# Cross-attention on one core: the input's half-precision parts are made in SBUF and turned by a DMA

## The chip, the cores and the metric

The kernel runs on one core of one Trainium2 chip. The metric is the device time of one execution in microseconds (us). A core has five engines that run their own instruction streams and wait for each other through semaphores: TensorE (PE), VectorE (DVE), ScalarE (ACT), GpSimd (POOL) and SyncE (SP), which here issues all DMAs. SBUF is the on-chip memory, PSUM the accumulator memory into which PE writes; DMAs move data between HBM and SBUF or inside SBUF.

## The reference

The input x has 2 batches of 2048 rows of 640 columns; the context has 154 rows of 1024 per batch, of which 150 are text and 4 are image tokens. With 20 heads of 32 columns:

```python
q = heads(hidden_states @ W_q)
k_t = heads(text_ehs @ W_k);  v_t = heads(text_ehs @ W_v)
probs_t = softmax(einsum('bhsd,bhtd->bhst', q, k_t) * attn_scale)
text_out = einsum('bhst,bhtd->bhsd', probs_t, v_t)
attn_scores = einsum('bhsd,bhnd->bhsn', q, heads(ip_ehs @ W_k_ip)) * attn_scale
qsem = _l2norm(einsum('bhst,bte->bhse', probs_t, text_ehs))
sem = einsum('bhse,bne->bhsn', qsem, _l2norm(ip_ehs))
probs_ip = softmax(attn_scores + SEM_SCALE * sem) * spatial_mask[None, None, :, None]
ip_out = einsum('bhsn,bhnd->bhsd', probs_ip, heads(ip_ehs @ W_v_ip))
out = (text_out + ip_out) @ W_out + b_out + hidden_states
```

## The kernel before

The rows of x are cut into 32 tiles of 128. A prologue prepares the context's tables and the split weights; then a loop runs over the tiles. Each tile has five groups of four heads (g = 0 to 4), and the work is software-pipelined by hand: while a tile's groups are scored, PE makes the queries of a later tile and the output product of an earlier one. Every engine's stream is written out in program order, nothing reorders it, and semaphores (`wait_ge`, `then_inc`) tie the streams together.

Numbers are kept exact enough by splitting each float32 operand into a high and a low float16 part, so a product takes three passes (high-high, high-low, low-high).

The input's way in the loop, for tile n+2 during tile n:
- ACT sums the squares of a row (`row_squares`, L610) in group 1;
- POOL makes the inverse norm and scales the rows (`unit_rows`, L434, L439, L444) into `x_hat` in group 2;
- PE turns `x_hat` in five 128x128 transposes into PSUM (`transpose_x`, L1173) late in group 3;
- ACT copies the high half out of PSUM (`x_high`, L603) and DVE makes the low half (`x_low`, L764), both at the head of group 4;
- PE multiplies with W_q (`queries`, L1185): 60 matmuls in group 4 and 15 in the next tile's group 0;
- ACT and DVE split the queries, and SP restacks them with 16 DMAs (`stack_queries`, L378).

Per group: PE makes scores (L1197); DVE takes the maximum (L925) and scales it (L760); ACT takes exponentials (L709); PE turns the main part of them (L1256); POOL splits the remaining columns (`split_rest`, L501, L502, L505), and PE turns these too (L1263) before ACT copies them (L603). PE multiplies with the table (L1240, L1247), DVE forms dot products (L941), and ACT copies the statistics (L603, 128x148).

POOL also scales the text part (`text_part`, L484) in group 2, adds the bias to the residual (`residual`, L490) in group 1 and takes two powers (`norm_inverse`, L476) in groups 3 and 4. DVE's tail of the previous tile, at the end of group 4 (`tail_b`, `tail_c`, L970 to L995), waits for both powers.

## Time and profile before

| | us |
|---|---|
| median of three runs | 891.6 |
| lowest and highest | 890.7, 892.49 |
| span of the profiled execution | 890.8 |
| PE busy | 773.2 (87%) |
| DVE busy | 756.5 (85%) |
| ACT busy | 585.0 (66%) |
| POOL busy | 474.6 (53%) |

The span is the time from the first to the last instruction of the profiled execution, which lies among the three runs. Busy time counts the computing instructions of an engine. Instructions overlap a little in a row of the timeline, since a group's time runs from the first start to the last end. A profile's "granted clock" is TensorE's clock as a share of full speed, 1.00 or 0.50 (2.4 or 1.2 GHz); over this execution it is 0.975 on average.

### The profile page before, as it was taken

How to read it: one execution, taken by the hardware profiler on the slowest of the kernel's cores; microseconds unless marked ns; L12 is line 12 of the kernel's file. 1: busy time of each engine (PE TensorE's matmuls, PEld its weight loads, DVE VectorE, ACT ScalarE, POOL GpSimd, SP SyncE). 2: the span in 40 equal slices, each digit the busy share in tenths (PEclk: the TensorE clock that was granted, in tenths of full speed). 3: DMA queues.
4: the chain of work that ended last, by engine and by line, in shares of the span. 5: the costliest groups of instructions: out<-in, count | busy, mean ns of one | idle time of the engine just before them, and what ended most of it. 6: DMA issues, size and time to landing. Idle time of an engine off the chain costs nothing.

```text
span 890.8 us, 25667 instructions
## 1 busy us (share of the span) xinstructions
PE 773.2 (87%) x8509; PEld 656.0 (74%) x8509; DVE 756.5 (85%) x2583; ACT 585.0 (66%) x1593; POOL 474.6 (53%) x734
## 2 busy tenths in 40 slices
PE   5996747899999999999999999999999999999785
PEld 3664547787877788878888887778787877788663
DVE  5538957999999999999999999999999999999872
ACT  1122858677777777777777777777777777777640
POOL 1211035565656666656666666656565656666552
PEclk9997969999999999999999999999999999999987
DMA  8473121222222222222222222222222222222100
GB/s 326 163 187 119 31 75 31 61 76 73 71 69 71 70 70 70 70 70 74 74 76 75 76 75 75 61 59 60 72 74 72 71 69 71 70 70 56 54 31 30
DMA packets 49892, 70.10 MB, mean 79 GB/s; under 512 B 15320, under 2 KB 31720, under 8 KB 49840
## 3 DMA queue, kind: packets, MB, share of 16 engines
q1 hardware_dynamic: 49840, 69.45, 26.2%
q8 instruction: 28, 0.46, 0.2%
q14 instruction: 24, 0.20, 0.1%
HBM read 36.41 MB, written 10.49 MB: 53 GB/s over the span
## 4 chain that ended last, share of the span: by engine, by line
PE 57%; DVE 17%; ACT 6%; issue 5%; SPq 1%; DMA 0%; POOL 0%; DVEq 0%; ACTq 0%; POOLq 0%
PE ps L1185 14%; PE ps L1221 11%; PE ps L1240 11%; DVE area L760 6%; PE ps L1197 6%; DVE area L925 6%; ACT area L709 5%; PE ps L1256 4%; DVE area L1002 3%; PE ps L1209 2%; PE ps L1247 2%; PE ps L1223 2%; PE ps L1173 2%; PE ps L1263 1%; SPq L378 1%
## 5 line engine op out<-in xcount | busy, mean ns | idle before, releaser
L603 ACT ACTIVATE area<-ps 128x512 f16<-128x512 f32 (+7 forms) x624 | 273.6, 462 | 149.3 <-PE ps L1256 45.0
L709 ACT ACTIVATE area<-ps,area,row_c 128x150 f32<-128x150 f32 x640 | 256.3, 484 | 49.5 <-DVE area L760 47.6
L1240 PE MATMUL ps<-t_main,area 128*128 128x187 f16 x1920 | 202.5, 246 | 3.5 <-ACT area L603 2.8
L1221 PE MATMUL ps<-wo_hl,area 128*128 128x320 f16 x960 | 163.8, 305 | 44.8 <-DVE area L1002 44.8
L501 POOL TENSOR_TENSOR area<-area,p_up 128x128 f32<-128x128 f32 x160 | 63.9, 400 | 248.4 <-ACT area L709 237.4
L1240 PEld LDWEIGHTS ps<-t_main,area 128*128 128x128 f16 x1920 | 156.5, 98 | 17.4 <-issue 11.4
L941 DVE CUSTOM_DVE_ANT_0 area<-ps,area 128x150 f32<-128x150 f32 x640 | 160.7, 305 | 9.3 <-PE ps L1247 9.2
L925 DVE TENSOR_REDUCE area<-ps 128x4 f32<-128x600 f32 x160 | 125.1, 782 | 45.9 <-PE ps L1197 38.8
L764 DVE SCALAR_TENSOR_TENSOR area<-ps,area 128x512 f16<-128x512 f32 (+2 forms) x256 | 158.4, 649 | 2.1 <-ACT area L603 1.5
L1221 PEld LDWEIGHTS ps<-wo_hl,area 128*128 128x128 f16 x960 | 91.6, 99 | 82.6 <-DVE area L1002 50.3
L1185 PE MATMUL ps<-area,wq_hl 128*128 128x128 f16 x2400 | 146.1, 220 | 3.2 <-DVE area L764 3.2
L1185 PEld LDWEIGHTS ps<-area,wq_hl 128*128 128x128 f16 x2400 | 138.4, 99 | 7.9 <-issue 3.9
L476 POOL TENSOR_TENSOR area<-area,minus_half 128x10 f32<-128x10 f32 x64 | 125.1, 1955 | 8.0 <-DVE area L962 8.0
L760 DVE TENSOR_SCALAR area<-area,row_c 128x4 f32<-128x4 f32 x160 | 99.3, 621 | 5.7
L1197 PE MATMUL ps<-k_tab,area 128*128 128x154 f16 x640 | 69.4, 231 | 33.8 <-ACT area L709 19.4
L1256 PE MATMUL ps<-ident,area 128*128 128x128 f32 x640 | 96.8, 274 | 0.5 <-issue 0.5
L1197 PEld LDWEIGHTS ps<-k_tab,area 128*128 128x128 f16 x640 | 47.1, 97 | 53.6 <-issue 50.9
L1247 PE MATMUL ps<-t_rest,area 128*128 128x118 f16 x640 | 86.3, 217 | 0.0
L505 POOL TENSOR_TENSOR area<-area 128x128 f16<-128x128 f32 x160 | 68.5, 428 | 22.9
L1256 PEld LDWEIGHTS ps<-ident,area 128*128 128x128 f32 x640 | 68.7, 142 | 0.6 <-issue 0.6
L502 POOL TENSOR_TENSOR area<-area,p_up 128x128 f16<-128x128 f32 x160 | 63.9, 399 | 0.0
L1223 PE MATMUL ps<-wv_hl,area 128*128 128x320 f16 x192 | 58.3, 303 | 0.0
(110 smaller groups left out, 962.6 us busy)
## 6 DMA issues: line engine op xcount, KB each, us to landing
area<-area SPq DMA_DIRECT2D x512, 40.0 KB, 1.9
x_in<-in_x SPq DMA_DIRECT2D x32, 320.0 KB, 3.0
area<-in_x SPq DMA_DIRECT2D x32, 320.0 KB, 3.3
out<-area SPq DMA_DIRECT2D x32, 320.0 KB, 2.3
area<-in_L_xattn_W_k SPq DMA_DIRECT2D x2, 1280.0 KB, 10.3
area<-in_L_xattn_W_v SPq DMA_DIRECT2D x1, 2560.0 KB, 17.8
area<-in_L_xattn_W_k_ip SPq DMA_DIRECT2D x1, 2560.0 KB, 10.6
area<-in_L_xattn_W_v_ip SPq DMA_DIRECT2D x1, 2560.0 KB, 9.9
```

The costliest lines, as they stand in the source:

```text
L476: nc.gpsimd.tensor_tensor(n_inv[:, heads], n_sq[:, heads], minus_half[:, heads], ALU.pow).then_inc(ninv_ready, 1)
L603: return nc.scalar.activation(o, i, ACT.Copy, scale=scale)
L709: last = nc.scalar.activation(e[:, g, j, :], src, ACT.Exp, bias=s_bias[:, par, j:j + 1], scale=row_c[:, u:u + 1])
L760: return nc.vector.tensor_scalar(o, i, s1, s2, op0, op1 or ALU.mult)
L764: return nc.vector.scalar_tensor_tensor(out=o, in0=i, scalar=f, in1=high, op0=ALU.mult, op1=ALU.subtract)
L925: nc.vector.tensor_reduce(s_max[:, par, :].rearrange("p (b h) -> p b h", b=2), src[:, :, :, 0:T], axis=AX_X, op=ALU.max).then_inc(max_read ...
L941: last = nc.vector.tensor_tensor_reduce(out=e[:, g, j, :], in0=ps[:, BANK_N + j // 2, lo:lo + T], in1=e[:, g, j, :], scale=1.0, scalar=0.0 ...
L1185: last = nc.tensor.matmul(ps_m[:, k * P:(k + 1) * P], wq_hl[:, w_part, c, k * P:(k + 1) * P], xT[:, x_part, c, :], start=(first and k in ( ...
L1197: last = nc.tensor.matmul(ps[:, BANK_B + j // 2, (j % 2) * TA:(j % 2 + 1) * TA], q_stack[:, u, j, g * P:(g + 1) * P], k_tab[:, j, b, g, :] ...
L1221: nc.tensor.matmul(dst, oT[:, o_part, c, :], wo_hl[:, w_part, c, cols], start=((o_part, w_part) == PASSES[0] and c == 0), stop=False)
L1240: nc.tensor.matmul(ps[:, BANK_N + pr, hh * W:(hh + 1) * W], eT[:, par, e_part, j * P:(j + 1) * P], t_main[:, t_part, b, g * HG + j, :], st ...
L1256: last = nc.tensor.transpose(ps[:, BANK_T, j * P:(j + 1) * P], e[:, g, j, TR:T], ident[:])
```

## The change

The two halves are made before the turn. POOL still scales the rows; ACT copies `x_hat` to float16 in SBUF (`x_hl`, high part); POOL subtracts to get the low part (`x_low` is now POOL's); and SP issues one DMA that transposes both halves, ten blocks of 128x128, from `x_hl` to `xT` (`transpose_x` is now SP's). PE, ACT's PSUM copy and DVE's low part drop out of that way. The factor 2^10 moves into the row norm, and DVE divides it out in the scores' factor.

```diff
+        x_hl = sb("x_hl", [P, 2, C], F16)
+        xT = sb("xT", [P, 2, CC, P], F16)
...
+            def transpose_x(n):
+
+                sp.wait_ge(x_lo, n + 1)
+                if not before(n, 1):
+                    sp.wait_ge(q_psum[1], n)
+                sp.sem_inc(xT_go, 1)
+                sp.dma_start_transpose(xT[:].rearrange("p a c s -> p (a c) s"),
+                                       x_hl[:].rearrange("p a c -> p (a c)")).then_inc(ld_xT, 16)
+
             inputs_read(sp)
+            transpose_x(0)
             stack_queries(0, 0)
+            transpose_x(1)
             stack_queries(1, 1)
...
                     if not (known(n) and n + 1 >= NT):
                         stack_queries(n + 1, 1 - u)
+                if loads_ahead(n):
+                    transpose_x(n + 2)
...
                 if not before(n, 1):
-                    pool.wait_ge(xT_psum, n)
+                    pool.wait_ge(x_lo, n)
...
+            def x_low(n):
+
+                pool.wait_ge(x_hi, n + 1)
+                nc.gpsimd.tensor_tensor(x_hl[:, LO], x_hat, x_hl[:, HI], ALU.subtract).then_inc(x_lo, 1)
...
                     if g == 2 and loads_ahead(n):
                         unit_rows(n + 2, u)
+                        x_low(n + 2)
                     if g == 2 and not before(n, 1):
                         text_part(n - 1, 1 - u)
...
-                nc.scalar.activation(x_junk, x_in[:, u, :], ACT.Square, accum_out=x_sq[:, u:u + 1]
+                nc.scalar.activation(x_junk, x_in[:, u, :], ACT.Square, scale=X_UP ** -1, accum_out=x_sq[:, u:u + 1]
...
             def x_high(n):
-                act.wait_ge(xT_psum, n + 1)
+                act.wait_ge(xhat_ready, n + 1)
                 if not before(n, 1):
-                    act.wait_ge(q_psum[1], n)
-                copy(xT[:, HI], ps_m[:, 0:C].rearrange("p (c s) -> p c s", c=CC), X_UP
-                     ).then_inc(xT_hi, 1)
+                    act.wait_ge(ld_xT, 16 * n)
+                copy(x_hl[:, HI], x_hat).then_inc(x_hi, 1)
...
-                    if g == 4 and loads_ahead(n):
-                        x_high(n + 2)
                     e_high(i, par)
...
+                    if g == 2 and loads_ahead(n):
+                        x_high(n + 2)
...
-                    if g == 4 and loads_ahead(n):
-                        x_low(n + 2)
                     e_low(i, par)
...
                 if 0 in chunks:
-                    pe.wait_ge(xT_lo, n + 1)
+                    pe.wait_ge(ld_xT, 16 * (n + 1))
...
-                        transpose_x(n + 2)
                     if g == 4 and loads_ahead(n):
                         queries(n + 2, range(4))
```

POOL in tile 1, group 2 and the start of group 3, before: the norm and row scaling (L434 to L444), the text scaling (L484), split 3 (L501 to L505) and the first power (L476).

```order
L434 TENSOR_TENSOR x_sqg<-x_sq,tiny 128x1 [waits xsq_ready]
L439 TENSOR_TENSOR x_rn<-x_sqg,minus_half 128x1 [waits rown_ready,xsq_guard]
L444 TENSOR_TENSOR area<-x_in,x_rn 128x640 [waits xT_psum,xrn_ready]
L484 TENSOR_TENSOR area<-area 128x640 [waits z_ready]
L501 TENSOR_TENSOR area<-area,p_up 128x128 [waits rT_psum,e_ready]
L502 TENSOR_TENSOR area<-area,p_up 128x2x64
L505 TENSOR_TENSOR area<-area 128x2x64 [waits rest_hi,rest_scaled]
L476 TENSOR_TENSOR area<-area,minus_half 128x10 [waits nsq_ready]
```

The same place on POOL in the changed kernel, whose lines are numbered anew (L459 is the row scaling, L506 the text scaling, L523 to L527 split 3, L498 the power).

```order
L449 TENSOR_TENSOR x_sqg<-x_sq,tiny 128x1 [waits xsq_ready]
L454 TENSOR_TENSOR x_rn<-x_sqg,minus_half 128x1 [waits rown_ready,xsq_guard]
L459 TENSOR_TENSOR area<-x_in,x_rn 128x640 [waits x_lo,xrn_ready]
L465 TENSOR_TENSOR x_hl<-area,x_hl 128x640 [waits x_hi]
L506 TENSOR_TENSOR area<-area 128x640 [waits z_ready]
L523 TENSOR_TENSOR area<-area,p_up 128x128 [waits rT_psum,e_ready]
L524 TENSOR_TENSOR area<-area,p_up 128x2x64
L527 TENSOR_TENSOR area<-area 128x2x64 [waits rest_hi,rest_scaled]
L498 TENSOR_TENSOR area<-area,minus_half 128x10 [waits nsq_ready]
```

The low part (L465) stands between the row scaling and the text scaling and waits for ACT's `x_hi`.

ACT in tile 0 from the end of group 2 to the head of group 4, before: the copies of the rest and of the statistics (L603, 128x256 and 128x148), the high part of the exponentials (128x512), those of the next group (L709), and the input's high part (128x640).

```order
L603 ACTIVATE area<-ps 128x256 [waits rT_psum]
L603 ACTIVATE area<-ps 128x148 [waits dots]
L603 ACTIVATE area<-ps 128x512 [waits prod,eT_psum]
L603 ACTIVATE area<-ps,row_ip 128x16 [waits max_ready]
L709 ACTIVATE area<-ps,area,row_c 128x150 [waits bias_ready]
L709 ACTIVATE area<-ps,area,row_c 128x150 x3
L603 ACTIVATE area<-ps 128x256 [waits rT_psum]
L603 ACTIVATE area<-ps 128x148 [waits dots]
L603 ACTIVATE area<-ps 128x640 [waits q_psum_4,xT_psum]
L603 ACTIVATE area<-ps 128x512 [waits prod,eT_psum]
```

The same place on ACT in the changed kernel, where the copies are line L624.

```order
L624 ACTIVATE area<-ps 128x256 [waits rT_psum]
L624 ACTIVATE area<-ps 128x148 [waits dots]
L624 ACTIVATE x_hl<-area 128x640 [waits ld_xT,xhat_ready]
L624 ACTIVATE area<-ps 128x512 [waits prod,eT_psum]
L624 ACTIVATE area<-ps,row_ip 128x16 [waits max_ready]
L729 ACTIVATE area<-ps,area,row_c 128x150 [waits bias_ready]
L729 ACTIVATE area<-ps,area,row_c 128x150 x3
L624 ACTIVATE area<-ps 128x256 [waits rT_psum]
L624 ACTIVATE area<-ps 128x148 [waits dots]
L624 ACTIVATE area<-ps 128x512 [waits prod,eT_psum]
```

The input's high part moved from the head of group 4 to the end of group 2, behind the copy of the statistics, and reads SBUF in place of PSUM.

## Rows read from the trace of the kernel before

**Rows 1.** One line, POOL's row scaling, from 280 to 460 us.
```profile
L444 POOL TENSOR_TENSOR area<-x_in,x_rn x8: 1252/1253/1253, 290.0 to 454.1; 128x640 f32<-128x640 f32 x8
```
**Rows 2.** Windows: window, length; busy of PE, PEld, DVE, ACT, POOL; clock, DMA.
```profile
396.00:419.38 23.38, 21.36 (x249) 18.42 (x246) 21.31 (x76) 17.07 (x47) 14.48 (x22) 1.00 0.24 70
```
**Rows 3.** Chain that ended last, 396 to 450 us: start, us, what.
```profile
413.75 0.69 PE ps L1173 x5
...
416.64 3.46 PE ps L1185 x60
```
**Rows 4.** Timeline of POOL: start, us, instruction, idle before it.
```profile
401.60 1.53 POOL L490 TENSOR_TENSOR area<-area,bias_sb 128x640 f32<-128x640 f32 x1
...
407.73 1.25 POOL L444 TENSOR_TENSOR area<-x_in,x_rn 128x640 f32<-128x640 f32 x1 [0.16 <-POOL x_rn L439]
408.94 1.28 POOL L484 TENSOR_TENSOR area<-area 128x640 f32<-128x640 f32 x1
410.69 0.40 POOL L501 TENSOR_TENSOR area<-area,p_up 128x128 f32<-128x128 f32 x1 [0.48 <-ACT area L709]
...
411.98 1.96 POOL L476 TENSOR_TENSOR area<-area,minus_half 128x10 f32<-128x10 f32 x1
413.97 0.40 POOL L501 TENSOR_TENSOR area<-area,p_up 128x128 f32<-128x128 f32 x1
...
415.26 1.95 POOL L476 TENSOR_TENSOR area<-area,minus_half 128x10 f32<-128x10 f32 x1
```
**Rows 5.** Timeline of ACT around 411 us, and the squares' line by form.
```profile
410.50 0.82 ACT L603 ACTIVATE area<-ps 128x256 f16<-128x256 f16 x2
411.66 0.60 ACT L603 ACTIVATE area<-ps 128x512 f16<-128x512 f32 x1 [0.35 <-PE ps L1256]
...
L610 ACT ACTIVATE area<-x_in 128x640 f32<-128x640 f32 x29 | 21.1, 729 | 0.0
```
**Rows 6.** Timeline of DVE over a tile, and the old low part by form.
```profile
397.33 0.78 DVE L925 TENSOR_REDUCE area<-ps 128x4 f32<-128x600 f32 x1 [0.29 <-issue]
...
407.82 1.19 DVE L760 TENSOR_SCALAR area<-area,row_c 128x4 f32<-128x4 f32 x1
...
412.05 0.23 DVE L760 TENSOR_SCALAR area<-area,row_c 128x4 f32<-128x4 f32 x1
...
417.96 0.35 DVE L970 TENSOR_TENSOR area<-area 128x80 f32<-128x80 f32 x1
...
420.71 0.78 DVE L925 TENSOR_REDUCE area<-ps 128x4 f32<-128x600 f32 x1
...
L764 DVE SCALAR_TENSOR_TENSOR area<-ps,area 128x640 f16<-128x640 f32 x28 | 22.9, 819 | 0.0
```
**Rows 7.** Timeline of PE, transposes of group 3's rest to group 4's.
```profile
413.48 0.27 PE L1263 MATMUL ps<-ident,area 128*128 128x128 f16 x2
...
416.37 0.28 PE L1263 MATMUL ps<-ident,area 128*128 128x128 f16 x2
```
**Rows 8.** DMA issues: count, KB each, median us to landing.
```profile
x_in<-in_x SPq DMA_DIRECT2D x32, 320.0 KB, 3.0
...
area<-in_L_xattn_W_v SPq DMA_DIRECT2D x1, 2560.0 KB, 17.8
```
**Rows 9.** Windows late in the span, then PE in the prologue (timeline).
```profile
858.50:861.80 3.30, 0.85 (x6) 0.64 (x6) 2.86 (x13) 1.03 (x3) 0.46 (x1) 0.97 0.01 2
861.80:865.20 3.40, 2.71 (x18) 2.48 (x19) 1.41 (x4) 0.99 (x2) 0.00 (x0) 0.50 0.01 2
...
79.73 6.07 PE L1185 MATMUL ps<-area,wq_hl 128*128 128x128 f16 x75 [2.84 <-DVE area L764]
...
97.02 4.35 PE L1185 MATMUL ps<-area,wq_hl 128*128 128x128 f16 x75
...
115.19 0.67 PE L1197 MATMUL ps<-k_tab,area 128*128 128x154 f16 x4 [9.36 <-DVE wv_hl L764]
```
**Rows 10.** Timeline of SP's queue, stacking of the first queries.
```profile
90.53 10.96 SPq L378 DMA_DIRECT2D area<-area  x16
```

More of the change, by code:

```diff
@@ L115, in xattn_program @@
         mx = sb("mx", [P, 16])
-        AREA = 29200
+        AREA = 28384
         area = sb("area", [P, AREA])
@@ L161, in xattn_program @@
         x_junk = part(P, C)
-        xT = part(P, 2, CC, P, dt=F16)
         q_hl = part(P, 2, CC * P, dt=F16)
@@ L201, in xattn_program @@
         (N_CTX, N_WK, N_WKI, N_WV, N_WVI, N_WQ, N_WO, M0) = range(8)
+        X_UP, Q_DOWN, P_UP = 2.0 ** 10, 2.0 ** -8, 2.0 ** 14
         def F(k):
@@ L227, in xattn_program @@
             sem(n) for n in ("xsq_ready", "xsq_guard", "xrn_ready", "xhat_ready", "rown_ready", "rowc_ready"))
-        xT_psum, xT_hi, xT_lo = (sem(n) for n in ("xT_psum", "xT_hi", "xT_lo"))
+        x_hi, x_lo, ld_xT, xT_go = (sem(n) for n in ("x_hi", "x_lo", "ld_xT", "xT_go"))
         q_psum, q_hi, q_lo = ([sem(n + "_0123"), sem(n + "_4")] for n in ("q_psum", "q_hi", "q_lo"))
@@ L260, in job_at @@
             return [k for k, j in enumerate(jobs) if j[0] == kind]
-        BESIDE = {job_at("kip_part")[0]: ("x", 0), job_at("kip")[0]: ("q", 0), job_at("g_rest")[0]: ("x", 1),
-                  job_at("wv")[0]: ("q", 1)}
+        BESIDE = {job_at("kip")[0]: 0, job_at("wv")[0]: 1}
         def inputs_read(eng):
@@ L386, in _ @@
                 if loads_ahead(n):
-                    sp.wait_ge(xhat_ready, n + 1)
+                    sp.wait_ge(x_lo, n + 1)
                     load_x(n + 2, u)
@@ L465, in _ @@
             across(4, N_WO)
+            x_low(0)
             unit_rows(1, 1)
+            x_low(1)
             across(5, N_WKI)
@@ L596, in xattn_program @@
         Q_COLS = (slice(0, 4 * P), slice(4 * P, C))
-        X_UP, Q_DOWN, P_UP = 2.0 ** 10, 2.0 ** -8, 2.0 ** 14
         @block.scalar
@@ L656, in _ @@
                     last.then_inc(tables_ready, 1)
+                if k == job_at("kip_part")[0]:
+                    x_high(0)
+                    x_high(1)
                 if k in BESIDE:
-                    what, n = BESIDE[k]
-                    if what == "x":
-                        x_high(n)
-                    else:
-                        q_high(n, n, 0)
-                        q_high(n, n, 1)
+                    n = BESIDE[k]
+                    q_high(n, n, 0)
+                    q_high(n, n, 1)
                 if who == "dve":
@@ L835, in factors @@
                     link(ts(F(SCR0), N(N_WQ), N(N_CTX)))
-                    link(ts(F(SCR0), F(SCR0), 2.0 ** -14))
+                    link(ts(F(SCR0), F(SCR0), 2.0 ** -14 * X_UP))
                     link(ts(F(C1), F(SCR0), N(N_WK)))
@@ L860, in row_factors @@
                 ts(row_ip[:, u:u + 1], row_n[:, u:u + 1], F(C2)).then_inc(rowc_ready, 1)
-            def x_low(n):
-                dve.wait_ge(xT_hi, n + 1)
-                low_part(xT[:, LO], ps_m[:, 0:C].rearrange("p (c s) -> p c s", c=CC), X_UP, xT[:, HI]
-                         ).then_inc(xT_lo, 1)
             def q_low(n, bank):
@@ L887, in _ @@
                 if k in BESIDE:
-                    what, n = BESIDE[k]
-                    if what == "x":
-                        x_low(n)
-                    else:
-                        q_low(n, 0)
-                        q_low(n, 1)
+                    q_low(BESIDE[k], 0)
+                    q_low(BESIDE[k], 1)
                 if kind == "mask":
@@ L1168, in run_job @@
                 return last
-            def transpose_x(n):
-                pe.wait_ge(xhat_ready, n + 1)
-                for c in range(CC):
-                    last = nc.tensor.transpose(ps_m[:, c * P:(c + 1) * P], x_hat[:, c * P:(c + 1) * P], ident[:])
-                last.then_inc(xT_psum, 1)
             def queries(n, chunks):
                 if 0 in chunks:
-                    pe.wait_ge(xT_lo, n + 1)
+                    pe.wait_ge(ld_xT, 16 * (n + 1))
                 for k in chunks:
@@ L1269, in _ @@
                 if k in BESIDE:
-                    what, n = BESIDE[k]
-                    if what == "x":
-                        if n:
-                            pe.wait_ge(q_lo[0], n)
-                            pe.wait_ge(q_lo[1], n)
-                        transpose_x(n)
-                    else:
-                        pe.wait_ge(wsplit_lo, 1)
-                        queries(n, range(CC))
+                    n = BESIDE[k]
+                    pe.wait_ge(wsplit_lo, 1)
+                    if n:
+                        pe.wait_ge(q_lo[0], n)
+                        pe.wait_ge(q_lo[1], n)
+                    queries(n, range(CC))
                 if k == job_at("kT")[0]:
```

## The prediction

> **What bounds the kernel now.** I read the stage windows first, to see whether one engine is full, then the chain of waits over one tile, then the timelines of the engines that the change touches. One tile of 128 rows takes 23.4 us: the eight starts of the row scaling span 164.1 us in seven tiles [rows 1]. In such a tile TensorE (PE) is busy 21.4 us of 23.38, VectorE (DVE) 21.3, ScalarE (ACT) 17.1 and GpSimd (POOL) 14.5 [rows 2]. PE and DVE hand the path to each other. In the chain [rows 3] the reader sees PE alone from the transposes of the next input (0.69 us) through the 60 query matmuls (3.46 us), with nothing between them but more of PE's work: the slots around the change are PE's. POOL is on no step of the chain, with 8.9 us of each tile free. That share misleads: the order on POOL is fixed, and its small jobs are wanted at given moments.
>
> I name moments in the tile from 397.33 (DVE's maximum of group 1) to 420.71 (the same one tile later) [rows 6]; its period is 23.38 us. "Split g" is POOL's three-instruction split of the exponentials of group g.
>
> **What is removed.** Per tile five PE transposes, 0.69 us on the path [rows 3]; ACT's copy out of PSUM ahead of group 4; DVE's low part, 0.82 us each [rows 6]. DVE's gain lies before the tail that starts at 417.96.
>
> **What is added, up to the transposing DMA.** ACT now makes the high half in group 2, behind the copy of the statistics. Those two copies end at 410.50 + 0.82 = 411.32 [rows 5]. The nearest row for 640 columns from SBUF is 0.73 us [rows 5], so the high half is ready at 412.05. ACT had 0.35 us idle there [rows 5], so the next copy slips by about 0.4 us, which PE does not see.
>
> POOL issues the new low part right behind the row scaling, which ends at 407.73 + 1.25 = 408.98 [rows 4], and there it must wait for ACT until 412.1. Queued behind it are the text scaling, split 3, a power, split 4 and a second power [rows 4]. Before, the text scaling and split 3 ran in just that time. The low part has 640 columns and two full inputs. Nearest are 1.25 us (one input repeated) and 1.53 (two float32 inputs) [rows 4]; the new one is half float16, and I take 1.41 from start to start. Now start to start from the old rows [rows 4]:
> - low part 412.11, text scaling 413.52;
> - text scaling to split: as between the row scaling and the text scaling, 1.21, with 0.03 for its longer run: split 3 starts at 414.76;
> - split to power: 411.98 - 410.69 = 1.29: power at 416.05, which is when split 3 is done; before, 411.98;
> - power to split 4: 1.93: 417.98; split 4 to the second power: 1.29: 419.27; its end 1.95 later: 421.22.
>
> Who waits for that? PE wants split 3 at 413.48 [rows 7], now gets it at 416.1 and stands empty for 2.5 us, against 0.69 us saved. It wanted split 4 at 416.37, after 2.89 us of which 0.69 were the transposes [rows 3, 7]; now that is 2.2 us after 416.1, at 418.3, and it waits until 419.3. Its 3.46 us of queries end at 422.9, and the scores of group 1 would let DVE go on at 423.4. DVE, however, wants both powers for its tail, which started at 417.96 and let the next maximum start at 420.71, 2.75 us later [rows 6]. Now the tail starts at 421.28 and the maximum at 424.03. From there the tile repeats: period 424.03 - 397.33 = 26.70, against 23.38: **+3.3 us per tile**. Nothing gives it back, as all that POOL waits for (the statistics, the high half) follows from that maximum.
>
> Tiles 1 to 29 have this chain: 29 x 3.3 = 96 us. Tile 0 has neither text scaling nor powers: split 3 late by 1.4 us less the 0.69 saved, take 1. The last two tiles load nothing ahead and stay. Bounds per tile: with 1.25 for the low part +3.1, with 1.53 and a contended tail +3.7, so 90 to 107 us.
>
> **POOL against DVE.** DVE's small scaling took 1.19 us beside POOL's row scaling, though 0.23 us where POOL ran a split [rows 6]. At 412.05 such a scaling meets the new low part. If it loses, the exponentials of group 4 come 1.4 us later, at 415.3, still before PE gets split 3 at 416.1: nothing while POOL is late, 0.7 us short of showing.
>
> **The transposing DMA.** It moves 320 KB in one SP instruction, after the 16 stacking DMAs, which SP has behind it by then. The input is ready at 413.5, the queries want it at 419.5, and the tail hides 0.6 us more: 6.6 us are free. Bounds: a plain 320 KB load lands after 3.0 us, the 2560 KB load after 17.8 [rows 8]. No row shows a transposing one. I take the near row with room, 3 to 6 us: hidden. Each us beyond 6.6 costs 1 us in every tile. SP's next output store waits behind it for nothing new.
>
> The skill's opinion, in sentences that the sum doesn't need: the Trainium skill, "VectorE: DVE Perf Modes", section "The three transpose paths", puts a 128x128 DMA transpose at 1309 ns against TensorE's 390 ns and prefers TensorE where PSUM will do. Ten blocks one after another would by that take an estimated 13.1 us, and the sum would be 96 + 29 x 6.5 = 285 us. This trace shows TensorE's side only, 0.69 us for five float32 blocks. The skill's "Advanced Engine Details and Errata", section "X-Bar Transpose (TRN2)", says instead that such DMAs are as fast as regular ones; by that 96 stays 96.
>
> **PE's clock.** Where PE was busy 0.85 us of 3.3, the granted clock fell afterwards to 0.50 for 3.4 us and more [rows 9]; at full tiles it is 1.00. The new hole of 2.5 us, followed by 2.2 us of work and another 1.0 us of hole, is not far from that. At half clock the 75 query matmuls took 6.07 us (part of them) against 4.35 [rows 9], so a fallen clock costs some 1.7 to 2.5 us. None in any tile is 0, all tiles 29 x 2.5 = 73. I take one tile in five, +10.
>
> **Prologue.** The second input's transposing DMA now stands behind the 16 stacking DMAs, 90.53 to 101.5 [rows 10]; it lands near 105, and the second query product, which began at 97.02 [rows 9], comes 8 us later. The old schedule had slack there, as PE idled 9.36 us before the first scores at 115.19 [rows 9]. I take +4, bounds 0 to 10.
>
> Sum: 96 + 1 + 10 + 4 = 111 us on a span of 890.8, so 1002; the median of the runs shown lies 0.8 above the span, so **1003 us**.
>
> **Rivals.**
> 1. The transposing DMA is the wait. If it needs 10 us from issue to landing, between the two loads of [rows 8], each tile gets 3.4 us more: 1003 + 99 = 1102; at the far bound of 17.8 us it is 11.2 x 29 = 325 more, 1328. For it: no row has this operation, and 6.6 us of cover is not much. Against: the plain load of the same size takes 3.0 us. 20%.
> 2. PE's clock falls in nearly every tile: 1003 - 10 + 73 = 1066. For it: the windows of [rows 9]. Against: between the two holes and behind them PE works without a pause, and in today's tiles, which have shorter holes, the clock never left 1.00 [rows 2]. 8%.
> 3. On the other side: POOL's free 8.9 us a tile absorb the low part, and only the savings stay: 30 x 0.69 = 21 us, so 870. It decides where split 3 ends: by 413.5 it is faster, and it is at 416.05 by my count. It would need the high half 2.6 us sooner, but ACT's own order puts it behind statistics that DVE ends at 411. 4%; a result within 0.2% (about what a measurement of this kernel can tell from no change) 1%.
>
> **How the numbers follow.** 67% for the forecast, with its own range 985 to 1035 (bounds of the low part, prologue 0 to 10, clock 0 to 30). The whole range reaches from 970 (DVE tail partly earlier than I count) to 1110, which takes in the second rival and the first one up to 10 us; what is left out is the slow part of the first and all of the third, some 15 in 100. Faster 0.04, same 0.01, slower 0.95.
>
> **What would show it.** In the changed profile POOL sits idle some 3 us ahead of the low part, released by ACT's high half; PE waits ahead of the transposes of the rest for POOL's split; DVE waits ahead of the tail for POOL's power; the period of a tile is 26.7 us. If PE instead waits ahead of the queries for the transposing DMA, the first rival holds; if the clock row shows 0.8 over whole tiles, the second. The forecast is wrong if the split's lateness doesn't reach PE or if the tail's wait is gone.

## The result and the profile after

The changed kernel takes 991.5 us (median of four runs, 990.4 to 992.3) against 892.05 for the kernel before on the same chip: a ratio of 1.111, interval 1.109 to 1.113. The profiled execution took 991.33 us with a span of 989.5, so 98.7 us more span than before. The forecast was 1003.

| | before, us | after, us |
|---|---|---|
| span of the profiled execution | 890.8 | 989.5 |
| period of a tile (starts of the row scaling) | 23.44 | 26.64 |
| first scores of the loop (end of the prologue) | 115.19 | 120.97 |
| granted clock, mean | 0.975 | 0.941 |

The page of the changed kernel: busy time, what ended last by engine, and the groups that the change touches (line, engine, operation, count, busy us and mean ns, idle time ahead of it and what ended most of it).

```profile
PE 785.4 (79%) x8349; PEld 667.2 (67%) x8349; DVE 774.0 (78%) x2551; ACT 590.0 (60%) x1593; POOL 515.8 (52%) x766
...
PE 30%; issue 25%; POOL 20%; DVE 17%; ACT 5%; DMA 1%; SPq 1%; POOLq 0%; DVEq 0%; ACTq 0%
...
L1188 PE MATMUL ps<-xT,wq_hl 128*128 128x128 f16 x2400 | 153.3, 226 | 15.2 <-DMA xT<-x_hl 15.2
...
L1266 PE MATMUL ps<-ident,area 128*128 128x128 f16 x320 | 46.6, 229 | 82.5 <-POOL area L527 82.4
...
L465 POOL TENSOR_TENSOR x_hl<-area,x_hl 128x640 f16<-128x640 f32 x32 | 44.7, 1398 | 99.9 <-ACT x_hl L624 90.0
```

PE is down to 79% of the span, and POOL, on no step of the chain through a tile before, holds 20% of the time. "Issue", time that the chain puts to no releaser, is up from 5% to 25%; in the tile below, 3.0 us of it is POOL's wait ahead of the low part (451.37 to 454.40). The last row points to the cause: POOL stood idle ahead of the new low part for 99.9 us in all, 90.0 of them for ACT's high half. The second half of it shows on PE, which stood idle 82.5 us ahead of the transposes of the rest, for POOL. The mean of the low part, 1.398 us, is near the 1.41 that I had taken.

The row scaling, from 280 to 480 us, stands for the period, as [rows 1] did before: seven tiles in 186.5 us.

```profile
L459 POOL TENSOR_TENSOR area<-x_in,x_rn x8: 1252/1252/1253, 290.0 to 476.5; 128x640 f32<-128x640 f32 x8
```

POOL's timeline in one tile (start, us, instruction, idle before it), the place of [rows 4]:

```profile
450.12 1.25 POOL L459 TENSOR_TENSOR area<-x_in,x_rn 128x640 f32<-128x640 f32 x1 [0.16 <-POOL x_rn L454]
454.40 1.40 POOL L465 TENSOR_TENSOR x_hl<-area,x_hl 128x640 f16<-128x640 f32 x1 [3.04 <-ACT x_hl L624]
455.76 1.27 POOL L506 TENSOR_TENSOR area<-area 128x640 f32<-128x640 f32 x1
456.99 0.40 POOL L523 TENSOR_TENSOR area<-area,p_up 128x128 f32<-128x128 f32 x1
...
458.27 1.96 POOL L498 TENSOR_TENSOR area<-area,minus_half 128x10 f32<-128x10 f32 x1
...
461.48 1.95 POOL L498 TENSOR_TENSOR area<-area,minus_half 128x10 f32<-128x10 f32 x1
```

After the wait of 3.04 us everything on POOL runs without a gap: low part, text scaling (L506), split 3 (L523), power (L498), split 4, power. That is one queue of 9 us that was cut loose by one late operand.

Who waits for it, on PE, ACT's side of the wait, and DVE (the place of [rows 5 to 7]):

```profile
458.37 0.28 PE L1266 MATMUL ps<-ident,area 128*128 128x128 f16 x2 [2.35 <-POOL area L527]
...
461.58 0.28 PE L1266 MATMUL ps<-ident,area 128*128 128x128 f16 x2 [0.73 <-POOL area L527]
461.70 3.51 PE L1188 MATMUL ps<-xT,wq_hl 128*128 128x128 f16 x60
465.05 0.43 PE L1200 MATMUL ps<-k_tab,area 128*128 128x154 f16 x4
...
453.60 0.73 ACT L624 ACTIVATE x_hl<-area 128x640 f16<-128x640 f32 x1
...
454.43 1.39 DVE L780 TENSOR_SCALAR area<-area,row_c 128x4 f32<-128x4 f32 x1
...
463.47 0.43 DVE L981 TENSOR_TENSOR area<-area 128x80 f32<-128x80 f32 x1 [1.53 <-POOL area L498]
...
466.31 0.77 DVE L936 TENSOR_REDUCE area<-ps 128x4 f32<-128x600 f32 x1
```

PE is held twice, 2.35 and 0.73 us. The wait that sets the period is the third: DVE's tail (L981) stands 1.53 us for POOL's second power, and the next maximum (L936) follows 2.84 us after the tail's start. PE's scores, which that maximum reads, end at 465.48, so PE has 0.83 us to spare there.

### The profile page after: what moved, and what is told of

Read it like the earlier page. It is cut to its first block, busy times and chain, and to the rows that moved or that the text cites. A ratio compares the mean times of both kernels' runs of the same rounds, so it can differ in the third digit from the quotient of the medians.

```text
span 989.5 us, 25435 instructions
## 1 busy us (share of the span) xinstructions
PE 785.4 (79%) x8349; PEld 667.2 (67%) x8349; DVE 774.0 (78%) x2551; ACT 590.0 (60%) x1593; POOL 515.8 (52%) x766
## 2 busy tenths in 40 slices
DMA packets 91875, 80.58 MB, mean 81 GB/s; under 512 B 57304, under 2 KB 73704, under 8 KB 91824
## 4 chain that ended last, share of the span: by engine, by line
PE 30%; issue 25%; POOL 20%; DVE 17%; ACT 5%; DMA 1%; SPq 1%; POOLq 0%; DVEq 0%; ACTq 0%
PE ps L1188 9%; PE ps L1243 6%; POOL area L459 4%; POOL area L506 4%; ACT area L729 4%; DVE area L936 3%; DVE area L780 3%; PE ps L1200 3%; POOL area L498 3%; PE ps L1259 2%; PE ps L1165 2%; POOL area L523 2%; POOL area L524 2%; PE ps L1224 2%; DVE area L952 2%
## 5 line engine op out<-in xcount | busy, mean ns | idle before, releaser
L624 ACT ACTIVATE area<-ps 128x512 f16<-128x512 f32 (+5 forms) x592 | 251.8, 445 | 179.9 <-PE ps L1259 51.0
L1243 PE MATMUL ps<-t_main,area 128*128 128x187 f16 x1920 | 218.6, 257 | 2.2 <-ACT area L624 2.0
L936 DVE TENSOR_REDUCE area<-ps 128x4 f32<-128x600 f32 x160 | 125.0, 781 | 88.0 <-PE ps L1200 82.5
L1243 PEld LDWEIGHTS ps<-t_main,area 128*128 128x128 f16 x1920 | 169.9, 103 | 13.0 <-issue 6.0
L523 POOL TENSOR_TENSOR area<-area,p_up 128x128 f32<-128x128 f32 x160 | 63.9, 400 | 216.6 <-ACT area L729 216.0
L1188 PE MATMUL ps<-xT,wq_hl 128*128 128x128 f16 x2400 | 153.3, 226 | 15.2 <-DMA xT<-x_hl 15.2
L1188 PEld LDWEIGHTS ps<-xT,wq_hl 128*128 128x128 f16 x2400 | 147.5, 102 | 16.6 <-issue 16.3
L784 DVE SCALAR_TENSOR_TENSOR area<-ps,area 128x512 f16<-128x512 f32 (+1 forms) x224 | 134.6, 624 | 5.9 <-ACT area L624 5.5
L780 DVE TENSOR_SCALAR area<-area,row_c 128x4 f32<-128x4 f32 x160 | 134.4, 840 | 5.7
L498 POOL TENSOR_TENSOR area<-area,minus_half 128x10 f32<-128x10 f32 x64 | 125.1, 1955 | 8.0 <-DVE area L973 8.0
L1266 PE MATMUL ps<-ident,area 128*128 128x128 f16 x320 | 46.6, 229 | 82.5 <-POOL area L527 82.4
L465 POOL TENSOR_TENSOR x_hl<-area,x_hl 128x640 f16<-128x640 f32 x32 | 44.7, 1398 | 99.9 <-ACT x_hl L624 90.0
L1266 PEld LDWEIGHTS ps<-ident,area 128*128 128x128 f16 x320 | 23.3, 101 | 90.3 <-POOL area L527 90.1
L527 POOL TENSOR_TENSOR area<-area 128x128 f16<-128x128 f32 x160 | 68.4, 427 | 22.9
```

The source lines that it names most:

```text
L498: nc.gpsimd.tensor_tensor(n_inv[:, heads], n_sq[:, heads], minus_half[:, heads], ALU.pow).then_inc(ninv_ready, 1)
L624: return nc.scalar.activation(o, i, ACT.Copy, scale=scale)
L780: return nc.vector.tensor_scalar(o, i, s1, s2, op0, op1 or ALU.mult)
L784: return nc.vector.scalar_tensor_tensor(out=o, in0=i, scalar=f, in1=high, op0=ALU.mult, op1=ALU.subtract)
L936: nc.vector.tensor_reduce(s_max[:, par, :].rearrange("p (b h) -> p b h", b=2), src[:, :, :, 0:T], axis=AX_X, op=ALU.max).then_inc(max_read ...
L1188: last = nc.tensor.matmul(ps_m[:, k * P:(k + 1) * P], wq_hl[:, w_part, c, k * P:(k + 1) * P], xT[:, x_part, c, :], start=(first and k in ( ...
```

## The experiments

A period is taken as above, from the first and last of 7 to 11 starts of the row scaling, and "first scores" is where the loop's first score matmul starts. Neighbouring tiles differ (before, they take 23.2 and 23.8 us in turn), so a period over an odd number of them is good to about 0.05 us. Each ratio is to the kernel before on the same chip.

### The low part behind split 3 on POOL (low_late)

```diff
                     if g == 2 and loads_ahead(n):
                         unit_rows(n + 2, u)
-                        x_low(n + 2)
...
+                    if g == 3 and loads_ahead(n):
+                        x_low(n + 2)
```

> The changed kernel with one POOL instruction moved: the input's low part stands behind split 3 instead of ahead of the text scaling. All work is the same. Theory 'order' (the loss is POOL standing still for ACT's high half with small jobs queued behind it): split 3 is back in time, the low part (1.40 us) only pushes the two powers by about 0.65 us, the tile's period falls from 26.64 to about 24.1 us, and the time is 910 to 922 us. Rival 'work' (POOL's 1.40 us and its collisions with DVE are the loss): the same work is there, the time stays within 10 us of 991. Rival 'turn' (the transposing DMA's landing or its traffic sets the pace): the DMA starts no earlier, the time stays near 991.

Measured: 920.8 us, ratio 1.032 (1.030 to 1.034). Ten row scalings start from 255.0 to 472.3, a period of 24.14. The low part on POOL, now behind split 3:

```profile
401.28 1.28 POOL L506 TENSOR_TENSOR area<-area 128x640 f32<-128x640 f32 x1
403.03 0.40 POOL L523 TENSOR_TENSOR area<-area,p_up 128x128 f32<-128x128 f32 x1 [0.48 <-ACT area L730]
...
404.36 1.40 POOL L465 TENSOR_TENSOR x_hl<-area,x_hl 128x640 f16<-128x640 f32 x1
405.71 1.96 POOL L498 TENSOR_TENSOR area<-area,minus_half 128x10 f32<-128x10 f32 x1
```

The low part no longer waits for anything, and split 3 has its old distance to the text scaling again [rows 4]. The same instructions with the same DMA thus cost 0.7 us a tile in place of 3.2: the change as such is not dear, its place in POOL's queue is. The prologue, with which this edit has nothing to do, kept its loss (first scores at 122.07).

### The low part nearly empty (low_small)

```diff
-                nc.gpsimd.tensor_tensor(x_hl[:, LO], x_hat, x_hl[:, HI], ALU.subtract).then_inc(x_lo, 1)
+                w = C if before(n, 2) else 2
+                nc.gpsimd.tensor_tensor(x_hl[:, LO, 0:w], x_hat[:, 0:w], x_hl[:, HI, 0:w], ALU.subtract
+                                        ).then_inc(x_lo, 1)
```

> The changed kernel with the low part made only for 2 of 640 columns from tile 2 on (the rest of the low halves is stale): POOL still waits for ACT at the same place, but the instruction itself shrinks from 1.40 to about 0.2 us. Theory 'order': the wait of 3.0 us stays and only 1.2 us of work go, so the period falls from 26.64 to about 25.45 us and the time to about 955 us. Rival 'work': nearly the whole loss goes, 895 to 905 us. Rival 'turn': no change, 991.

Measured: 955.3 us, ratio 1.070 (1.068 to 1.073); nine starts from 255.9 to 459.9, a period of 25.50. The waits of this kernel (who waited for whom, us in all, times, longest):

```profile
POOL x_hl L466 <- ACT x_hl L626: 89.6, 31, 3.0
```

The work of the low part is worth 1.14 us a tile. The remaining 2.06 stay though the instruction is down to 0.20 us; what is left at that place is the wait, 89.6 us where the changed kernel had 90.0.

### The low part without the wait for ACT (no_hi_wait)

```diff
                 sp.wait_ge(x_lo, n + 1)
+                sp.wait_ge(x_hi, n + 1)
...
                     pool.wait_ge(x_lo, n)
+                    pool.wait_ge(x_hi, n)
...
-                pool.wait_ge(x_hi, n + 1)
-                nc.gpsimd.tensor_tensor(x_hl[:, LO], x_hat, x_hl[:, HI], ALU.subtract).then_inc(x_lo, 1)
+                pool.wait_ge(xhat_ready, n + 1)
+                if not before(n, 1):
+                    pool.wait_ge(ld_xT, 16 * n)
+                nc.gpsimd.tensor_tensor(x_hl[:, LO], x_hat, x_hat, ALU.subtract).then_inc(x_lo, 1)
```

> The changed kernel with a low part that doesn't read the high half: POOL subtracts x_hat from itself (a zero low half, same 640 columns), so it needn't wait for ACT; SP waits for both halves before it turns them. Theory 'order': the low part runs right behind the row scaling, split 3 ends at about 412.9 in the old tile's time, and the period is about 23.5 us: 898 to 908 us. Rival 'work': the same work and collisions stay, over 970 us. Rival 'turn': the DMA still starts only once both halves are there, hardly earlier than a microsecond; over 970 us.

Measured: 904.0 us, ratio 1.013 (1.010 to 1.015); ten starts from 250.0 to 463.3, a period of 23.70. POOL's low part, which starts right behind the row scaling, then DVE's tail, which still waits a little:

```profile
441.28 1.25 POOL L469 TENSOR_TENSOR x_hl<-area 128x640 f16<-128x640 f32 x1 [0.16 <-POOL area L461]
...
450.21 0.43 DVE L985 TENSOR_TENSOR area<-area 128x80 f32<-128x80 f32 x1 [0.48 <-POOL area L502]
```

Without the wait 2.94 us of the 3.20 are gone. The pieces don't add: the work alone costs 0.26 us where POOL has its slack, and 1.14 behind the wait, where the slack is spent. The third rival (POOL's free time absorbs the low part) is therefore nearly true of the work and false of the wait.

### Three transposing DMAs in place of one (dma_thrice)

```diff
-                sp.dma_start_transpose(xT[:].rearrange("p a c s -> p (a c) s"),
-                                       x_hl[:].rearrange("p a c -> p (a c)")).then_inc(ld_xT, 16)
+                for k in range(3):
+                    sp.dma_start_transpose(xT[:].rearrange("p a c s -> p (a c) s"),
+                                           x_hl[:].rearrange("p a c -> p (a c)")
+                                           ).then_inc(ld_xT if k == 2 else ld_rep, 16)
+                    if k < 2:
+                        sp.wait_ge(ld_rep, n * 32 + 16 * (k + 1))
+                        sp.sem_inc(xT_go, 1)
```

> The changed kernel with each transposing DMA issued three times in a row, each behind the landing of the one before; PE waits for the third. Landing goes from 3.4 us to about 10.3 us. Theory 'order', with 6.6 us of cover for the DMA: 3.7 us more per tile and about 13 us in the prologue, 1110 us, up to 1170 if PE's clock falls in the longer hole. Rival 'turn' (no cover): 6.9 us more per tile, over 1200 us. If the cover is larger than counted: below 1080 us.

Measured: 1183.6 us, ratio 1.326 (1.323 to 1.329), mean clock 0.864; seven starts from 276.0 to 470.4, a period of 32.4, 5.8 us over the changed kernel. I had expected 3.7 from the DMA, and up to 1170 with the clock; it came out above that. SP and PE in one tile:

```profile
508.00 8.23 SPq L390 DMA_TRANSPOSE xT<-x_hl  x3
...
518.32 6.20 PE L1193 MATMUL ps<-xT,wq_hl 128*128 128x128 f16 x60 [3.92 <-DMA xT<-x_hl]
```

The windows around it (window, length, busy of PE, PEld, DVE, ACT, POOL, then granted clock and DMA):

```profile
510.40:514.40 4.00, 3.93 (x28) 3.40 (x28) 1.84 (x4) 2.52 (x8) 3.86 (x6) 0.58 0.53 102
514.40:518.30 3.90, 0.01 (x1) 0.00 (x0) 3.34 (x19) 1.12 (x4) 2.28 (x4) 0.85 0.62 153
518.30:524.50 6.20, 6.18 (x63) 6.18 (x64) 0.19 (x1) 0.00 (x0) 0.00 (x0) 0.54 0.37 115
```

The DMA term held: the queries start 10.32 us after the first of the three was issued, where the changed kernel's start 5.79 us after its one (455.91 to 461.70). That is 4.53 us later, and less the 0.83 us that PE has to spare it is the 3.7 us that I had expected. What I had sized too small comes behind it: PE stood for 3.9 us, then the clock was at 0.54, near its lower level, over just the 60 query matmuls, which took 6.20 us here and some 5.05 in the neighbouring tiles, not 3.51. That is 2.1 us a tile on average, and 3.7 + 2.1 = 5.8. (The prologue lost 14.7 us against the changed kernel, first scores at 135.69, where I had expected 13.) The run says two things on the changed kernel. When the DMA is late, PE waits for it ahead of the queries, and there it would be seen; and a fallen clock is dear where PE sets the end.

### The low part on DVE, one group ahead of its old low part (low_on_dve)

```diff
-                nc.gpsimd.tensor_tensor(x_hl[:, LO], x_hat, x_hl[:, HI], ALU.subtract).then_inc(x_lo, 1)
...
+            def x_low(n):
+                dve.wait_ge(x_hi, n + 1)
+                nc.vector.tensor_tensor(x_hl[:, LO], x_hat, x_hl[:, HI], ALU.subtract).then_inc(x_lo, 1)
...
+                    if g == 3 and loads_ahead(n):
+                        x_low(n + 2)
                     e_low(i, par)
```

In the prologue DVE makes it between its table jobs.

> The changed kernel with the low part back on DVE, where it now reads SBUF: it stands in group 3 behind the scaling for group 4. POOL's stream is that of the kernel before. Theory 'order': nothing is queued behind a wait on POOL, so split 3 and the powers are on time; the low part ends near 413.1 in the old tile's time, the DMA lands 3.4 us later at 416.6, some 0.7 us after PE, without its transposes, would want it. Period about 23.4 us, 892 to 903 us with the longer prologue. If DVE's instruction with two SBUF inputs is held up by POOL's power beside it (up to 1.9 us), 920 to 950 us. Rival 'turn' (the SBUF halves and the DMA are the loss wherever the low part is made): near 991.

Measured: 893.0 us (ten runs), ratio 1.0015 (0.9998 to 1.0033), no difference from the kernel before; ten starts from 268.8 to 478.3, a period of 23.28. DVE's row:

```profile
389.88 0.82 DVE L876 TENSOR_TENSOR x_hl<-area,x_hl 128x640 f16<-128x640 f32 x1
```

DVE needs 0.82 us where POOL needs 1.40, and no queue stands behind the wait. The first scores are at 116.94. With the transposing DMA and without a held queue the kernel is even with the old one. The two periods, 23.28 and 23.44, each cover an odd number of unequal tiles. Over 26 tiles of the loop they are 23.33 and 23.41, so about 0.1 us is gained in each tile, and 1.8 us are lost in the prologue. PE's five transposes a tile, gone, bring almost nothing here; what holds the tile in their place is not taken apart by this run.

### The second transposing DMA ahead of the stacking (turn_ahead)

```diff
             transpose_x(0)
-            stack_queries(0, 0)
             transpose_x(1)
+            stack_queries(0, 0)
             stack_queries(1, 1)
```

> The changed kernel with the second input's transposing DMA issued ahead of the first 16 stacking DMAs, in the prologue only. The second query product then starts some 10 us sooner. Theory 'two chains': the prologue's +5.8 us are set by two late things of nearly equal length, this product and the factors on DVE, which come 4.2 us later because POOL's low part of the second tile waits for the first DMA; undoing one leaves the other, so only 1 to 2 us go: about 990. Rival 'one chain' (the stacking DMAs alone delay the prologue): 5 to 6 us go, 986.

Measured: 989.9 us, ratio 1.111 (1.108 to 1.115). First the changed kernel's PE in the prologue:

```profile
108.98 6.08 PE L1188 MATMUL ps<-xT,wq_hl 128*128 128x128 f16 x75 [7.43 <-DMA xT<-x_hl]
...
120.97 0.43 PE L1200 MATMUL ps<-k_tab,area 128*128 128x154 f16 x4 [1.45 <-ACT wv_hl L624]
```

Then the same place with the DMA ahead:

```profile
101.97 4.35 PE L1188 MATMUL ps<-xT,wq_hl 128*128 128x128 f16 x75
...
119.87 0.67 PE L1200 MATMUL ps<-k_tab,area 128*128 128x154 f16 x4 [9.09 <-DVE wv_hl L784]
```

The queries come 7 us sooner, the first scores only 1.1. The other 4.7 us of the prologue's 5.8 stay; PE now waits for the factors on DVE, which points to a second chain. It starts on POOL, shown here in the changed kernel:

```profile
84.99 1.40 POOL L465 TENSOR_TENSOR x_hl<-area,x_hl 128x640 f16<-128x640 f32 x1 [2.43 <-ACT x_hl L624]
92.20 0.38 POOL L470 PARTITION_ALL_REDUCE mx<-mx  x1 [5.81 <-issue]
113.69 0.35 POOL L470 PARTITION_ALL_REDUCE mx<-mx  x1 [21.12 <-DVE mx L796]
```

The all-reduces over the weights' maxima stand behind the low parts of the first two tiles; before, they were at 87.51 and 109.49, 4.7 and 4.2 us sooner. It is the fault of the loop again, though the wait, 2.43 us, is only half of it; the other half is the work of the two low parts. low_on_dve, which takes both off POOL, has its first scores 4.0 us sooner than the changed kernel.

### The bulky POOL work spread over the groups, with the old way of the input (spread_before, spread_before_again)

This run asks what the moments of POOL's work are worth at all. It is the kernel before, with the residual in group 0, the row scaling in group 1 and the text scaling in group 2, each started only when DVE's small scaling of the next group is done:

```diff
-                    if g == 1 and not before(n, 2):
+                    i = n * NG + g
+                    if g == 0 and not before(n, 2):
+                        pool.wait_ge(bias_ready, i + 2)
                         residual(n - 2, u)
-                    if g == 2 and loads_ahead(n):
+                    if g == 1 and loads_ahead(n):
+                        pool.wait_ge(bias_ready, i + 2)
                         unit_rows(n + 2, u)
+                    if g == 2:
+                        pool.wait_ge(bias_ready, i + 2)
```

(ACT's squares go from group 1 to group 0.)

> The kernel before, with three long POOL instructions moved to where DVE has no small scaling to do: the residual into group 0, the row scaling into group 1 (the squares on ACT one group earlier), and the text scaling behind group 3's scaling, each behind a wait for that scaling. Theory 'collision on the path': DVE's scalings of groups 2 and 3 fall from 1.50 and 1.19 us to 0.23, and PE gets back what it waits for today after them, about 0.8 and 0.4 us: period about 22.2 us, 850 to 868 us. Rival 'off the path': 885 to 893.

> The spread version of the kernel before once more, to stand beside the next one on the same chip: 838 to 844 us.

Measured: 841.3 us, ratio 0.944 (0.941 to 0.948), and on another chip 843.1, ratio 0.944 (0.942 to 0.946); eleven starts from 256.7 to 473.0, a period of 21.63 against an expected 22.2. One group of each kernel tells why, DVE's scaling of the maxima. In the kernel before and in the changed kernel:

```profile
L760 DVE TENSOR_SCALAR area<-area,row_c 128x4 f32<-128x4 f32 x160 | 99.3, 621 | 5.7
...
L780 DVE TENSOR_SCALAR area<-area,row_c 128x4 f32<-128x4 f32 x160 | 134.4, 840 | 5.7
```

and in the spread kernel:

```profile
L765 DVE TENSOR_SCALAR area<-area,row_c 128x4 f32<-128x4 f32 x160 | 36.7, 229 | 5.7
```

Four numbers per partition took 0.62 us on average before and 0.84 in the changed kernel, up to 1.50 beside a 128x640 operation of POOL. In the spread kernel they took 0.23 us in all 160 cases. The work of POOL is the same, only its moments are not. Not all work of POOL lengthens the scaling: in the spread kernel one of 0.23 us (393.58) ran beside POOL's power (393.14, 1.96 us).

DVE's 160 scalings are 62.6 us shorter in all, 1.96 a tile, and the kernel gained 50 us, 1.8 a tile; the page of the kernel before has this line at 6% of the chain that ended last. The run also lets POOL's splits come earlier, but that is no rival for the gain: over the whole span PE waited for a split 3.4 us before and 5.0 us in the spread kernel.

### The same on the changed kernel (spread_after)

The spread above, the high half on ACT in group 1, the low part on POOL in group 2 behind DVE's small scaling, and the second transposing DMA ahead of the stacking.

```diff
+                    if g == 2:
+                        pool.wait_ge(bias_ready, i + 2)
+                    if g == 2 and loads_ahead(n):
                         x_low(n + 2)
...
-                    if g == 2 and loads_ahead(n):
+                    if g == 1 and loads_ahead(n):
                         x_high(n + 2)
```

> The changed kernel with the same moves, the high half one group earlier on ACT (group 1), the low part in group 2 behind group 3's scaling, and both transposing DMAs of the prologue ahead of the stacking. Theory 'order': with the high half made long before POOL wants it, POOL never stands still for it, split 3 is ready before PE asks, and the change keeps its savings of 0.69 us of PE per tile: period 21.5 to 22 us, 835 to 860 us, below the spread version of the kernel before by 5 to 20 us. Rival 'turn' or 'work': above the spread version of the kernel before by over 20 us.

Measured: 844.5 us, ratio 0.948 (0.944 to 0.952); eleven starts from 262.2 to 477.6, a period of 21.54. The time is in the expected range, but I had expected it 5 to 20 us below spread_before on the same chip, and it is 3 us above, which the intervals don't part from even. POOL:

```profile
395.34 1.40 POOL L465 TENSOR_TENSOR x_hl<-area,x_hl 128x640 f16<-128x640 f32 x1 [0.68 <-DVE area L786]
...
402.44 1.95 POOL L498 TENSOR_TENSOR area<-area,minus_half 128x10 f32<-128x10 f32 x1
```

From the low part on POOL runs without a gap again, and DVE's tail starts at 404.43, when the second power ends. The share of what ended last, by engine, on the page of this kernel:

```profile
PE 50%; DVE 17%; POOL 11%; issue 10%; SPq 6%; ACT 3%; DMA 2%; POOLq 0%; DVEq 0%; ACTq 0%
```

and of spread_before:

```profile
PE 71%; DVE 16%; issue 5%; SPq 4%; POOL 2%; DMA 2%; ACT 1%; POOLq 0%; DVEq 0%; ACTq 0%
```

POOL's queue in groups 2 to 4 is full and has taken PE's place on the path in part of the tiles, 11% against 2%. Prologue: first scores at 120.23 against 114.27 in spread_before, so 6.0 us are lost there. The period is shorter by only 0.1 us, and 29 tiles of that don't pay for it.

### The spread with the low part on DVE (spread_dve)

As spread_after, but DVE makes the low part at the end of its group 2, and in the prologue between two table jobs.

```diff
                         group_dots(i - 1, (g - 1) % NG, u if g >= 1 else 1 - u)
+                    if g == 2 and loads_ahead(n):
+                        x_low(n + 2)
```

> The spread version of the changed kernel with the low part taken off POOL and given to DVE, at the end of group 2; the rest, the transposing DMA included, stays. Theory 'order': what kept the spread version of the changed kernel at 21.54 us a tile against 21.63 is POOL's queue, which now holds the low part ahead of split 3 and the powers and makes DVE's tail wait for the second power; without it PE's 0.69 us come through: period about 21.0 us, 822 to 834 us with 1 to 3 us more prologue. Rival 'PE's transposes were never worth their time' (DVE bounds the tile once it has the low part): period 21.5 or more, 838 to 850 us.

Measured: 836.3 us, ratio 0.937 (0.936 to 0.939), the shortest of all; eleven starts from 259.5 to 472.9, a period of 21.34, first scores at 118.72. I had expected 822 to 834 with a period of 21.0, so this is a small miss. SP and PE in one tile show one thing that came up:

```profile
426.59 11.35 SPq L380 DMA_DIRECT2D area<-area  x16
438.10 1.36 SPq L389 DMA_TRANSPOSE xT<-x_hl  x1
...
439.41 0.43 PE L1207 MATMUL ps<-k_tab,area 128*128 128x154 f16 x4 [0.80 <-DMA area<-area]
```

PE waits 0.80 us for the last stacking DMAs, whose issue fills SP from 426.59 to 437.94; in the chain from 420 to 446 us they have 38.9%. Over the whole span it is less: SP's queue holds 8% of the chain, and DVE's share has grown to 28%, from 16% in spread_before. So the rival of this run, that DVE bounds the tile once it has the low part, is not out: the measured period lies between the two forecasts, and which of SP and DVE is the next limit stays open. DVE's low part takes 0.82 us here too (393.10), but this time it coincides with POOL's split, and there POOL looks to be the one held up, 1.04 us against a median of 0.40 for that line:

```profile
393.13 1.04 POOL L517 TENSOR_TENSOR area<-area,p_up 128x128 f16<-128x128 f32 x1
```

On the same chip it is 0.8% below spread_before_again, so most of the gain over the kernel before comes from POOL's moments, and only the last 0.8% from the new way of the input with the low part on DVE.

## Why the prediction held, point by point

**The mechanism.** It said: the low part waits for ACT's high half in POOL's fixed order, and what is queued behind it makes PE and then DVE late. Each step is in the trace, and no_hi_wait and low_late show that it is the cause, not a companion: with the low part behind split 3, or without the wait, 2.5 and 2.9 us of the 3.2 are gone. The moments below count from the maximum of group 1:

```profile
439.72 0.78 DVE L936 TENSOR_REDUCE area<-ps 128x4 f32<-128x600 f32 x1 [0.29 <-issue]
```

| | forecast | measured |
|---|---|---|
| low part starts | 14.78 | 14.68 |
| text scaling | 16.19 | 16.04 |
| split 3 | 17.43 | 17.27 |
| first power | 18.72 | 18.55 |
| split 4 | 20.65 | 20.47 |
| second power | 21.94 | 21.76 |
| tail of DVE | 23.95 | 23.75 |
| next maximum | 26.70 | 26.59 |

All are 0.1 to 0.2 us early, since ACT's high half ended 0.1 sooner and the low part ran 0.05 shorter; the tail then took 2.84 us, not 2.75. PE's waits of 2.35 and 0.73 us stand against 2.5 and 1.0.

**The period's term.** 29 x 3.3 = 96 was forecast, 29 x 3.20 = 93 came. Half of the difference is the base: I set 26.70 against one tile's 23.38, where [rows 1] give 23.44. Tile 0's 1 us is too small to be found.

**The clock's term: the step that failed.** I put +10, one tile in five at up to 2.5 us. Both factors were wrong. Two windows of the changed kernel, each from the end of PE's hole ahead of split 3's transposes (busy times, then clock and DMA):

```profile
616.30:619.70 3.40, 3.20 (x28) 2.80 (x29) 1.70 (x3) 2.57 (x8) 3.26 (x6) 0.72 0.97 278
458.30:461.70 3.40, 2.48 (x28) 2.13 (x29) 2.40 (x10) 2.58 (x8) 3.26 (x6) 1.00 0.95 290
```

Of the 22 tiles whose hole of 2.3 us ends between 298 and 857 us, 13 have a mean clock of 0.50 to 0.75 over the 3.3 us behind it, and the other nine have 1.00. So the clock fell in some 60% of the tiles, behind a hole of the same length in all of them. But it cost next to nothing. PE and DVE in a tile where it fell:

```profile
616.39 0.28 PE L1266 MATMUL ps<-ident,area 128*128 128x128 f16 x2 [2.34 <-POOL area L527]
...
618.32 1.15 PE L1243 MATMUL ps<-t_main,area 128*128 128x187 f16 x6
...
619.78 4.22 PE L1188 MATMUL ps<-xT,wq_hl 128*128 128x128 f16 x60
...
624.34 0.78 DVE L936 TENSOR_REDUCE area<-ps 128x4 f32<-128x600 f32 x1
```

Six main matmuls took 1.15 us where the quiet tile's took 0.66, and the queries 4.22, not 3.51. Yet from split 3's transposes to the next maximum it is 624.34 - 616.39 = 7.95 us, and in the quiet tile 466.31 - 458.37 = 7.94. In all 22 tiles DVE's tail starts 5.1 us after these transposes, whatever the clock did. The slow stretch eats PE's second wait (0.73 us, now gone) and then nearly all of its 0.83 us to spare, because DVE's tail and not PE sets the end. My own chain already had the tail 0.6 us behind PE, and I did not let the clock's term run through it. This is also how the second rival fell: its condition (the clock falls in nearly every tile) came true in part, and its price, 2.5 us for each such tile, in none. dma_thrice is the other side: there PE was on the path, and 2.1 us a tile were paid.

**The transposing DMA, first rival.** Its row among the DMA issues (count, median us to landing):

```profile
xT<-x_hl SPq DMA_TRANSPOSE x32, 3.4
```

Its issue in SP's timeline:

```profile
455.91 1.38 SPq L389 DMA_TRANSPOSE xT<-x_hl  x1
```

It lands after 3.4 us, at the low end of my 3 to 6, and from its issue to the queries' start there are 5.79 us, with PE's 0.83 to spare 6.6, as forecast. PE waited for it twice in the whole span, 15.2 us, both in the prologue. The rival is out. The Trainium skill, "VectorE: DVE Perf Modes", section "The three transpose paths", puts one 128x128 transpose by DMA at 1309 ns. An estimate of ten of them one after another, 13.1 us, is not what this DMA took, and the measurement decides. The Trainium skill, "Advanced Engine Details and Errata", section "X-Bar Transpose (TRN2)", has such DMAs as fast as regular ones. With that the trace roughly agrees: 3.4 us against the 3.0 of a plain load of the same size before [rows 8].

**POOL against DVE.** The small scaling did lose to the low part (454.43, 1.39 us against 0.23 before [rows 6]) and was hidden, as forecast for that case. One reading in the prediction was wrong: it sets the old 0.23 us beside a split, but the scaling at 412.05 [rows 6] ran beside the power that started at 411.98 [rows 4]. Beside a split, spread_after has one of 0.41 us (402.09). I counted the encounter as a risk of the change; the spread kernels show that such encounters with 128x640 operations cost the kernel before 1.8 us of each tile.

**Prologue.** +4 forecast, +5.8 measured, within 0 to 10. That the number is near is luck. The late second query product was there (108.98 against 97.02), but undoing it gave only 1.1 us (turn_ahead). The larger part, some 4 of the other 4.7 us, came from the all-reduces behind the low parts in POOL's queue, on which I had no term, though it is the mechanism that I had found in the loop: low_on_dve, which takes both low parts off POOL, has +1.75.

**The sum.** 92.8 + 5.8 = 98.6 of the measured 98.7. The forecast's 111 was 12 too high: 10 of the clock, 3 of the period, 1 of tile 0, less 2 for the prologue. (The bounds of my terms add up to 983 to 1040, a little wider than the 985 to 1035 that I wrote.)

**The third rival** (870) fell with the wait. What its idea was worth is low_on_dve: with no queue held, the change is even, not 21 us faster, so PE's 0.69 us a tile did not come through.

What stays open: why spread_after and spread_before are so near each other was read from the chain and the timeline and not tried by taking a piece of POOL's work away, other than by spread_dve, which moves it. Why the clock fell behind some of the equal holes and not behind others stays open too.

## What to carry to other kernels

On an engine with a fixed order, a wait costs what is queued behind it: before giving an idle engine a job, ask when its last operand is ready and who wants the jobs behind it; the same 1.4 us of work cost 3.2 us a tile ahead of the small jobs and 0.7 behind the one that was wanted first. A loss of PE's clock is to be run through the same chain as any other delay: here it was free, since another engine's chain ended later by more than PE lost. And where VectorE's small instructions take five times their normal time in some places, look at what GpSimd does at those moments: moving three of its jobs behind the small instructions gave 5.6%, the new way of the input 0.8% on top.

## What the runs showed of the hardware

- A transposing DMA of 320 KB inside SBUF (ten blocks of 128x128 float16) landed in 3.4 us; its issue held SP 1.37 us, where a plain DMA's takes 0.33. The packets of the whole run went from 49,892 to 91,875, and the plain loads of x came to 3.9 us (median to landing) from 3.0.
- An element-wise difference of 128x640 took 1.40 us on POOL and 0.82 on DVE. The 0.82 stayed the same beside POOL's power (389.88) and beside POOL's split (393.10), but the split then read 1.04 us in place of 0.40. A scaling of 128x4 on DVE took up to 1.50 us beside a 128x640 operation of POOL, 0.23 beside POOL's power on 128x10, though that runs for 1.96 us, and 0.23 alone.
- Behind PE's holes of 2.3 us the granted clock was 0.50 to 0.75 over the next 3.3 us in 13 of 22 tiles and 1.00 in the other nine. Behind holes of 3.9 us (dma_thrice) it was 0.54 over the 60 query matmuls, in the tile shown.
